# Eight-core attention and memory-trace block: split fp32 products replaced by plain fp32 products, with near constants moved to GpSimd and input loads reordered

### Which function is being tuned?

```python
def attention(query, key, value, braak_embed, braak_stages):
    q = query + braak_embed[braak_stages][..., None]
    attn = softmax(einsum('bsd,btd->bst', q, key))
    return einsum('bst,btd->bsd', attn, value)

def traces(x, ...):                      # 4 taus, T = 256, E = 256
    ctx = causal_ema(x, tau_ctx)         # h = alpha * h + b_t
    wg = sigmoid(einsum(concat([x, ctx]), Wg) + bg)
    gated = x * wg
    h1 = gelu(einsum(x, Wn1) + bn1)      # Wn1 has 64 rows
    mod = 0.5 + sigmoid(einsum(h1, Wn2) + bn2)
    traces = vmap(lambda tau, m: causal_ema(gated * m, tau))(tau_raws, mod)
    temporal = einsum('dbtc,dc->btc', traces, softmax(blend))
    gate = sigmoid(einsum(temporal, Wtemp) + btemp)
    soma = gelu(einsum(x, Wsoma) + bsoma)
    return layernorm(einsum(soma * gate, Wout)) * gamma + beta

x = x + attention(x, f, f, embed, stages)   # f: fside, [32, 256, 256] like x
x = x + traces(x, ...)
```

### What was edited?

- The low parts and their subtractions on VectorE and GpSimd are gone, with the copies on ScalarE that made the high parts. Attention, gates, context, the 64-row layer, the modulation product and soma use one plain fp32 matmul where there were three fp32r matmuls (two for the modulation).
- GpSimd makes twelve of the sixteen near constants' low parts (j = 4 to 15) instead of four, so VectorE makes four instead of twelve.
- Keys and x of both pairs are sent for earlier in the list of loads, and the weights later. The hidden weights come once, not twice.
- The context scan writes to its own SBUF tile and reads the copy `x2T` for the first pair.
- The order of steps on PE, ACT, DVE and POOL in the first third is changed; there are fewer `spin` steps, and the first attention of pair 0 precedes the second pair's scores.

```diff
-        WH, WL = (sb(n, [P, PARTS[2] + CT * D], F32R) for n in ("WH", "WL"))
-        def packed(at, tiles, n):
-            return [w[:, at:at + tiles * n].rearrange("p (t n) -> p t n", n=n) for w in (WH, WL)]
-        Wg = packed(0, 2 * CT, D)
-        Wn1 = packed(2 * CT * D, CT, P)
-        Ws = packed(PARTS[1], CT, D)
-        Wa = packed(PARTS[2], CT, D)
-        assert WC == 5 * CT * D + CT * P
+        PARTS = [0, 2 * CT * D + CT * P // 2, 3 * CT * D + CT * P // 2, WC]
...
-        ctxh, ctxl = (sb(n, [P, CT * NB * S], F32R) for n in ("ctxh", "ctxl"))
-        probTh, probTl = sb("probTh", [P, ST, NB, S], F32R), sb("probTl", [P, ST, NB, S], F32R)
+        x2T, x2T_even = sb("x2T", [P, CT, NB, S]), sb("x2T_even", [P, CT, 2, NB, S // 2])
+        contexts = sb("contexts", [P, 2, CT, NB, S])
+        probT = sb("probT", [P, ST, NB, S])
         mN = sb("mN", [P, NB * ST, NT])
         ms = sb("ms", [P, 2, N], F32R)
...
@@ -345,21 +324,21 @@
             load_xT(0)
             load_kT(0)
             load_xT(1)
+            load_kT(1)
             load_kn(0)
-            load_kT(1)
+            load_next_rows(xTs, x_chn, xT_in, 0)
             load_next_rows(kTs, f_chn, kT_in, 0)
-            load_next_rows(xTs, x_chn, xT_in, 0)
             load_xn(0)
             load_kn(1)
+            load_next_rows(xTs, x_chn, xT_in, 1)
             load_next_rows(kTs, f_chn, kT_in, 1)
-            load_weights(1)
             load_xn(1)
             load_weights(0)
-            load_next_rows(xTs, x_chn, xT_in, 1)
             load_rows()
             load_next(kns[1], f_pos[1], k_in[NB])
+            load_weights(1)
+            load_next(xns[1], x_pos[1], x_in[NB])
             load_weights(2)
...
+            def both_weights():
                 pool.wait_ge(w_in[0], 16)
-                wg = raw[0][:, 0:2 * CT * D].rearrange("p (h n) -> p h n", h=2)
-                pool.tensor_tensor(both_x, wg[:, 1, :], wg[:, 0, :], ALU.add).then_inc(c_wg, 1)
...
-            def next_keys_low():
-                pool.wait_ge(knh_sb, NB + 1)
-                pool.tensor_tensor(knl[:, :, :, :], kns[1], knh[:, :, :, :].bitcast(F32), ALU.subtract).then_inc(knl_pool, 1)
...
@@ -521,24 +458,23 @@
             clear_rows()
             constants()
             identity()
-            keys_low(0)
-            keys_low(1)
+            near_powers(4)
+            near_low(4)
+            near_powers(6)
+            near_low(6)
+            near_powers(8)
+            near_low(8)
+            first.residual_beta()
+            near_powers(10)
+            near_low(10)
             near_powers(12)
-            hidden_weights_low()
-            mods_weights()
-            first.residual_beta()
-            gate_weights_low(0)
-            soma_weights_low()
-            gate_weights_low(1)
-            gate_weights()
-            next_keys_low()
+            near_low(12)
             near_powers(14)
-            near_low(12)
             near_low(14)
+            both_weights()
             first.leaving(0)
             first.leaving(1)
             second.add(3)
-            both_weights_low()
             second.add(4)
             second.add(5)
             second.add(6)
...
@@ -702,33 +603,22 @@
                         act.activation(by_parity(soma[:, pr, t, :]), parity(tailP[:, t, :]), ACT.Gelu,
                                        bias=bsC[:, t:t + 1]).then_inc(soma_sb, 1)
-                def prob_high(b):
+                def keep_turned_prob(b):
                     need(act, pT_ps, (s + 1) * 2 + b + 1)
                     if s == 0:
                         act.wait_ge(att_ps, b + 1)
-                    act.copy(probTh[:, :, b, :], attP[:, b, :].rearrange("p (t s) -> p t s", t=ST)).then_inc(pT_sb, 1)
-                def x2_high(b):
+                    act.copy(probT[:, :, b, :], attP[:, b, :].rearrange("p (t s) -> p t s", t=ST)).then_inc(pT_sb, 1)
+                def keep_turned_x2(b):
                     need(act, x2T_ps, (s + 1) * 2 + b + 1)
                     if s < 0:
-                        act.copy(x2_plain[0][:, :, b], recP[:, b, :].rearrange("p (t s) -> p t s", t=CT)).then_inc(x2h_sb, 1)
+                        act.copy(x2T[:, :, b], recP[:, b, :].rearrange("p (t s) -> p t s", t=CT)).then_inc(x2T_sb, 1)
                     else:
-                        act.wait_ge(soma_ps, 2)
-                        act.wait_ge(g_dv, 2)
-                        act.copy(x2h[:, :, :, b], attP[:, b, :].rearrange("p (t i q) -> p t q i", t=CT, q=2)).then_inc(x2h_sb, 1)
-                def x2_whole(b):
-                    if s < 0:
-                        act.wait_ge(x2l_dv, b + 1)
-                    else:
-                        act.wait_ge(g_dv, CT)
-                        act.wait_ge(x2T_ps, NB + b + 1)
-                    act.copy(x2T[:, :, b], (recP if s < 0 else attP)[:, b, :].rearrange("p (t s) -> p t s", t=CT)).then_inc(x2T_sb, 1)
+                        act.copy(x2T_even[:, :, :, b], attP[:, b, :].rearrange("p (t i q) -> p t q i", t=CT, q=2))\
+                           .then_inc(x2T_sb, 1)
                 def tanh_rows(b):
...
                 def first_hidden_gelu():
                     act.wait_ge(h1_ps, NB)
-                    low = slice(0, P // 2)
-                    act.activation(nearP[0][low, :], nearP[0][low, :], ACT.Gelu, bias=bn1C[low, :]).then_inc(h1_act, 1)
...
-            def thrice(dst, l, r, first, last):
-                pe.matmul(dst, l[0], r[0], start=first, stop=False)
-                pe.matmul(dst, l[1], r[0], start=False, stop=False)
-                return pe.matmul(dst, l[0], r[1], start=False, stop=last)
-            def blocks(w, k, e):
-                return [v[:, k, e * P:(e + 1) * P] for v in w]
+            def product(dst, w, k, e, rhs):
+                return pe.matmul(dst, w[:, k, e * P:(e + 1) * P], rhs, start=(k == 0), stop=(k == CT - 1))
...
@@ -1065,11 +904,11 @@
                 def soma_sums(e):
                     if s == 0:
-                        pe.wait_ge(w_low[1], 1)
+                        pe.wait_ge(w_in[1], 16)
                     need(pe, g_dv, s * 2 + e + 1)
                     for k in range(CT):
-                        xs = [v[:, k] for v in x2_plain] if s == 0 else both(x2h, x2l, k)
-                        ins = thrice(tailP[:, e, :], blocks(Ws, k, e), xs, k == 0, k == CT - 1)
+                        xs = x2T[:, k].rearrange("p b s -> p (b s)") if s == 0 else x2T_even[:, k].rearrange("p q b i -> p (q b i)")
+                        ins = product(tailP[:, e, :], Ws, k, e, xs)
                     ins.then_inc(soma_ps, 1)
                 def turn_prob(b):
@@ -1118,13 +957,12 @@
                 def attend(b):
-                    need(pe, pTl_dv, (s + 1) * 2 + b + 1)
-                    need(pe, knl_pool, b + 1 if s < 0 else NB + 1)
+                    need(pe, pT_sb, (s + 1) * 2 + b + 1)
+                    pe.wait_ge(k_in[b if s < 0 else NB], 16)
                     for t in range(ST):
                         for k in range(ST):
-                            ins = thrice(attP[:, b, t * D:(t + 1) * D],
-                                         [v[:, k, b, t * P:(t + 1) * P] for v in (probTh, probTl)],
-                                         [v[:, b, k, :] for v in (knh, knl)], k == 0, k == ST - 1)
+                            ins = pe.matmul(attP[:, b, t * D:(t + 1) * D], probT[:, k, b, t * P:(t + 1) * P],
+                                            kns[pa][:, b, k, :], start=(k == 0), stop=(k == ST - 1))
                     ins.then_inc(att_ps, 1)
...
@@ -1153,58 +991,42 @@
                 def first_hidden(b):
+                    pe.wait_ge(w_in[0], 16)
+                    pe.wait_ge(x2T_sb, b + 1)
+                    for k in range(CT):
+                        ins = pe.matmul(nearP[0][0:P // 2, of(b)], Wn1[:, k, :], x2T[:, k, b],
+                                        start=(k == 0), stop=(k == CT - 1))
+                    ins.then_inc(h1_ps, 1)
+                def first_gates(b):
                     if b == 0:
-                        pe.wait_ge(c_wn1, 1)
-                    pe.wait_ge(x2l_dv, b + 1)
-                    low, up = slice(0, P // 2), slice(P // 2, P)
-                    dst = nearP[0][low, of(b)]
-                    for k in range(CT):
-                        h, l = (v[:, k, b] for v in x2_plain)
-                        pe.matmul(dst, Wn1[0][:, k, low], h, start=(k == 0), stop=False)
-                        pe.matmul(dst, Wn1[0][:, k, up], h, start=False, stop=False)
-                        ins = pe.matmul(dst, Wn1[0][:, k, low], l, start=False, stop=(k == CT - 1))
-                    ins.then_inc(h1_ps, 1)
...
                 def first_gates_context(b):
-                    if b == 0:
-                        pe.wait_ge(w_low[0], 2)
-                    pe.wait_ge(ctxl_dv, b + 1)
+                    pe.wait_ge(scan_dv, CT * (b + 1))
                     for e in range(CT):
```

(192 more changed lines are left out.)

134 lines of the change are left out of this document (30 added, 104 removed).

### Where does the old version spend its time?

How to read it: one execution, slowest core, us unless ns; L and a number is a source line. 1 busy time by engine, 2 the same in 40 slices (tenths; PEclk the granted TensorE clock), 3 DMA queues, 4 the chain that set the end, 5 groups by cost and what they waited for, 6 DMA issues and landing times.

```text
span 100.9 us, 1699 instructions; the slowest of 8 cores (98.4 to 100.9 us)
## 1 busy us (share of the span) xinstructions
PE 91.7 (91%) x525; PEld 75.8 (75%) x525; DVE 76.8 (76%) x164; ACT 53.5 (53%) x143; POOL 62.7 (62%) x67
## 2 busy tenths in 40 slices
PE   6999199999999999998999999999999999979920
PEld 2356176897898987787668999898988899967810
DVE  0762227989895999999998989887966995285791
ACT  5188752999999994099546736320570303004630
POOL 6000220358993939069989889798498988780440
PEclk9999957999999999999999999999999999999999
DMA  1677899989500000000000000000000000002044
GB/s 43 222 110 108 304 347 329 220 88 412 211 0 0 0 0 0 6 0 0 0 0 0 0 0 10 0 0 0 0 0 0 3 6 0 0 0 104 0 175 136
DMA packets 3632, 7.16 MB, mean 71 GB/s; under 512 B 418, under 2 KB 1064, under 8 KB 3624
## 3 DMA queue, kind: packets, MB, share of 16 engines
q1 hardware_dynamic: 3624, 7.06, 24.8%
HBM read 6.01 MB, written 1.05 MB: 70 GB/s over the span
## 4 chain that ended last, share of the span: by engine, by line
PE 55%; DVE 16%; DMA 8%; POOL 6%; issue 5%; ACT 3%; SPq 3%; POOLq 0%; DVEq 0%
PE nearP L1035 10%; DMA kT<-in_f_chn 8%; PE recP L1141 5%; POOL acc L472 5%; PE tailP L1096 4%; PE tailP L1052 4%; PE attP L1096 3%; PE attP L1052 3%; PE tailP L1280 3%; DVE prod L1558 3%; DVE x2n L1658 2%; DVE acc L1566 2%; PE nearP L1116 2%; DVE near L1525 2%; PE attP L1006 2%
## 5 line engine op out<-in xcount | busy, mean ns | idle before, releaser
L472 POOL TENSOR_TENSOR acc<-acc,prod 128x832 f32<-128x832 f32 (+12 forms) x26 | 28.7, 1104 | 5.9 <-POOL acc L472 2.9
L1558 DVE TENSOR_TENSOR prod<-nearP,gT 128x448 f32<-128x448 f32 (+11 forms) x44 | 21.4, 516 | 4.9 <-PE nearP L1035 4.5
L1035 PE MATMUL nearP<-ms,near 128*128 128x256 f32 (+4 forms) x64 | 18.2, 370 | 0.3 <-DVE ms L1688 0.2
L1035 PEld LDWEIGHTS nearP<-ms,near 128*128 128x128 f32 x64 | 10.7, 189 | 2.8 <-issue 0.8
L451 POOL TENSOR_TENSOR knl<-kn,knh 128x512 fp32r<-128x512 f32 x2 | 2.6, 1284 | 15.6 <-ACT knh L665 15.6
L973 PE MATMUL nearP<-still 128*128 128x512 bf16 x21 | 8.3, 539 | 1.0 <-DVE still L1460 1.0
L495 POOL TENSOR_TENSOR lv<-mN,leave 128x512 f32<-128x512 f32 x4 | 6.8, 1705 | 3.3 <-ACT mN L806 3.3
L1141 PE MATMUL recP<-gn,lv 128*128 128x256 f32 x32 | 8.0, 383 | 0.3 <-DVE Hw L1669 0.2
L625 ACT ACTIVATE near<-wrep,evenless 128x256 fp32r<-128x256 f32 x16 | 7.4, 520 | 0.0
L1052 PE MATMUL attP<-kT,xT 128*128 128x256 f32 x16 | 5.2, 486 | 2.1 <-DMA kT<-in_f_chn 2.1
L1141 PEld LDWEIGHTS recP<-gn,lv 128*128 128x128 f32 x32 | 5.7, 189 | 1.5 <-issue 0.6
(11 more groups left out here) (220 smaller groups left out, 273.8 us busy)
## 6 DMA issues: line engine op xcount, KB each, us to landing
prod<-in_weights SPq DMA_DIRECT2D x1, 640.0 KB, 9.0
xT<-in_x_chn SPq DMA_DIRECT2D x2, 256.0 KB, 4.4
kT<-in_f_chn SPq DMA_DIRECT2D x2, 256.0 KB, 5.7
kn<-in_f_pos SPq DMA_DIRECT2D x2, 256.0 KB, 8.0
y<-in_f_chn SPq DMA_DIRECT2D x2, 256.0 KB, 8.0
gT<-in_x_chn SPq DMA_DIRECT2D x2, 256.0 KB, 9.0
xn<-in_x_pos SPq DMA_DIRECT2D x2, 256.0 KB, 8.5
soma<-in_f_pos SPq DMA_DIRECT2D x1, 512.0 KB, 12.7
```

The source lines that it names most:

```text
L472: pool.tensor_tensor(d, d, src, ALU.add).then_inc(near_pool, 1)
L1035: ins = pe.matmul(p[:, at:at + CHN * k], near[:, j, t * P:(t + 1) * P], ms[:, pr, :].rearrange("p (c k) -> p c k", k=CH)[:, :, 0:k], start ...
L1558: dve.tensor_tensor(dst, src, gv, ALU.mult).then_inc(near_dv, 1)
```

### How fast was the old version?

| | before |
|---|---|
| time, median of 3 (lowest to highest) | 102.88 us (102.02 to 109.34) |
| profiled execution, time | 102.78 us |
| span of its slowest core (core 6) | 100.9 us |
| spans of the eight cores | 98.4 to 100.9 us |
| mean granted TensorE clock, core 6 / all cores | 0.983 / 0.964 to 1.0 |
| busy on core 6: PE, weight load, DVE, ACT, POOL | 91.7, 75.8, 76.8, 53.5, 62.7 us |
| chain that ended last, by engine | PE 55%, DVE 16%, DMA 8%, POOL 6%, issue 5%, ACT 3% |

### What did the forecast say?

Limits differ by stretch: VectorE from 35.7 to 49.4 us, TensorE from 49.4 to 81.5 us. Sum: 102.9 + 2.6 - 1.5 - 0.7 = 103.3 us, range 100.6 to 105.6 us.

### Faster or slower?

The kernel now needs 3.4% more time.

| | before | after |
|---|---|---|
| span of the profiled cores | 98.4 to 100.9 us | 103.0 to 107.0 us |
| cores with a granted clock of at least 0.995, over all executions: median span | 98.75 and 99.2 us (two chips, 24 and 28 cores) | 103.4 us (37 cores) |
| ratio of the times, after to before | | 1.034, 95% interval 1.020 to 1.047 |
| first near unit starts, profiled cores | 33.2 to 33.8 us (seven cores), 35.7 us (one) | 34.0 to 37.5 us |
| from there to the end of GpSimd's last add | 52.8 to 52.9 us on every core | 56.2 to 56.3 us on every core |

The kernel became slower by about 3.4%.

What follows compares the result with a forecast made beforehand.

Steps and rivals of the forecast that it cites:

- the early part: Up to the first near unit: removed low parts and earlier keys against some 2.2 us more on PE, net -0.7 us.
- the stretch limited by VectorE: From 35.7 to 49.4 us: two to three low parts go, PE has room for +1.4 us; counted -1.5 us.
- the one limited by TensorE: From 49.4 to 81.5 us: 24 dearer products +2.2 us, modulation about +0.4 us; together +2.6 us, all on the path.
- What was left out behind them: The last 19.4 us, said not to be touched by the change.
- The price for one product: On PE: plain fp32 costs 0.09 us more per 256 columns, four products taking 1.73 instead of 1.37 us.
- The gain from earlier keys: Early part: keys one load earlier start the second scores about 1 us sooner, maybe at full clock.
- The constants on GpSimd: Slow side: GpSimd's twelve constants could come late and hold up near units; slower by over 2% given 0.24.

### Why was the prediction wrong?

The main cause of the loss is the price of plain fp32 on TensorE. With three fp32r matmuls put back in the changed kernel, full-clock cores took 97.25 instead of 103.4 us. With plain products alone put into the kernel before, they took 103.55 instead of 98.75 us. Two edits in opposite directions give 6.1 and 4.8 us (on two chips the kernel before differed by 0.45 us). The forecast was 103.3 us, no change within 2%, with a range up to 105.6 us; the kernel was slower by 3.4% (2.0% to 4.7%), about 106 us.

By the prediction's own stretches, slowest core of the profile before to slowest core of the profile after, the early part was counted at -0.7 us and came to +1.9 us, the stretch limited by VectorE at -1.5 us and came to +0.2 us, and the one limited by TensorE at +2.6 us and came to +3.4 us. What was left out behind them grew by 0.6 us.

**The price for one product was right.** The prediction took 0.09 us more for each product of 256 columns. The trace of after has 1.73 us for four, and the trace of before had 1.37 us. The Trainium skill ("FP8 and Floating Point Precision", TensorE Precision Notes) says that true fp32 takes four passes through the array. The traces nearly agree: four plain products took 1.73 us, and four single fp32r matmuls 0.46 us (a third of 1.37 us), a factor of 3.8. The split by hand issues three.

**The early part failed, by the most.** The prediction let the removed low parts and hand-overs shorten the chain from the first pair's scores to the first near unit by more than the dearer products cost there, and counted -0.7 us. They shortened nothing. From the end of these scores to the first near unit the kernel before takes 19.8 to 20.0 us on six of eight cores, and the changed kernel with three fp32r matmuls 19.8 us on each of the four cores with the full granted clock there. With plain products it is 22.3 us on all eight cores, so the price is in full on this path, 2.5 us. The prediction also read one core, whose first near unit started at 35.7 us; the seven others of the same execution started theirs at 33.2 to 33.8 us.

**The gain from earlier keys was not there either.** The prediction expected keys one load earlier to start the first pair's second scores 1 us sooner, maybe at full clock. In the changed kernel one core still waited for these keys, until 11.55 us instead of 12.36 us, and then took 3.65 us for four products at half the granted clock. Over the eight cores the first pair's scores took 3.6 to 7.4 us in both kernels.

**A slack of the kernel before went away.** There, the first scores of two cores ended early, by 12.2 us, which gained nothing. A core whose first scores took 3.62 us started its near units at 33.54 us, and one where they took 5.38 us at 33.82 us: in the first, VectorE waited 1.3 us for the last load of x and added the bias at 21.5 us, and the second pair's scores waited for that. The change brings that load forward, and on all eight cores the near units follow the first scores by the same 22.3 us. So every delay in these scores passes through: 3.62 us of scores give 34.47 us, 5.38 us give 36.10 us, and 6.75 us give 37.38 us. The first pair's scores and the first near unit of before (core 1, with VectorE's wait, and core 5) in the timelines of TensorE and VectorE:

```profile
8.56 3.62 PE L1052 MATMUL attP<-kT,xT 128*128 128x256 f32 x16
...
21.46 0.69 DVE L1491 TENSOR_TENSOR gT<-tailP,gT 128x512 f32<-128x512 f32 x1 [1.28 <-DMA gT<-in_x_chn]
...
33.54 0.73 PE L1035 MATMUL nearP<-ms,near 128*128 128x512 f32 x2 [0.28 <-DVE ms L1688]
```

```profile
8.65 5.38 PE L1052 MATMUL attP<-kT,xT 128*128 128x256 f32 x16 [0.39 <-DMA kT<-in_f_chn]
...
33.82 0.73 PE L1035 MATMUL nearP<-ms,near 128*128 128x512 f32 x2 [0.23 <-DVE ms L1688]
```

of after (cores 6 and 3):

```profile
8.55 3.62 PE L891 MATMUL attP<-kT,xT 128*128 128x256 f32 x16
...
34.47 0.71 PE L874 MATMUL nearP<-ms,near 128*128 128x512 f32 x2
```

```profile
8.32 6.75 PE L891 MATMUL attP<-kT,xT 128*128 128x256 f32 x16 [0.69 <-DMA kT<-in_f_chn]
...
37.38 0.71 PE L874 MATMUL nearP<-ms,near 128*128 128x512 f32 x2
```

and of the changed kernel with three fp32r matmuls (core 4):

```profile
8.39 3.62 PE L903 MATMUL attP<-kT,xT 128*128 128x256 f32 x16
...
31.80 0.71 PE L886 MATMUL nearP<-ms,near 128*128 128x512 f32 x2
```

So the cores of one execution spread over 4.0 us in the changed kernel (103.0 to 107.0 us) where seven of eight lay within 0.9 us before, and the metric takes the slowest. A granted clock at half its full value in those matmuls is the lower of TensorE's two levels, 1.2 instead of 2.4 GHz. It fell there after TensorE had waited 0.4 to 2.2 us for keys or x; another core of the kernel before waited 2.0 us for keys and kept the full clock.

**The stretch limited by VectorE gave nothing.** The prediction counted -1.5 us between the first near unit and the third group of states products, since VectorE had 13.5 of 13.7 us busy and loses two to three low parts, and said that TensorE had room for 1.4 us of dearer products. TensorE was busy 12.97 of these 13.70 us, so its room was 0.7 us. What failed is that both terms were added as if the limit stayed with VectorE. Measured over the whole stretch: 13.7 to 13.8 us before, 13.9 to 14.0 us after. Up to the first states product it is 11.6 us before and 11.8 us after, 10.5 us with three fp32r matmuls, and 12.1 us with plain products in the kernel before. VectorE's relief is real (1.1 us), but TensorE has 11.70 of 11.70 us busy once it comes, and the dearer products take it all back.

**The stretch limited by TensorE was right, and not complete.** The prediction counted +2.6 us. From the first states product to the last add the kernel before takes 41.2 to 41.3 us, and with plain products alone 43.6 us: +2.3 us. The changed kernel takes 44.4 to 44.5 us. Most of the rest is a collision that the prediction did not see: VectorE's sum of 960 columns, SBUF to SBUF, took 3.27 us instead of 1.2 us, because GpSimd's residual plus beta had started first. With that step moved ahead the changed kernel took 102.7 instead of 103.7 us, and the stretch from the first near unit to the last add was 0.7 us shorter. The Trainium skill ("SBUF — State Buffer", SBUF: two separate sides) says that VectorE with two SBUF inputs and a GpSimd operation that reads SBUF take a shared port pair in turn, whoever starts first, for the whole instruction. The runs agree: whichever step started second was the one that grew, VectorE to 3.27 us in the changed kernel and GpSimd from 2.36 to 3.28 us in the kernel with plain products only.

**The constants on GpSimd did no visible harm.** The prediction had named them as the slow side. The near products of the stretch behind the first near unit had no wait on them in the chain of waits, and that stretch kept its length. Together with the residual plus beta they slowed two of VectorE's context scans (3.2 instead of 1.3 us on one core), off the path. They were not tried apart.

**What the rest of the change is worth.** Less work on VectorE, ScalarE and GpSimd, fewer hand-overs and earlier loads gave 1.5 us at the old price of a product (97.25 against 98.75 us) and 0.1 us at the new one (103.4 against 103.55 us), where TensorE's own work fills the path. The traces put the gain ahead of the first near unit, and there they point to the loads: that unit starts at 31.2 to 33.4 us with three fp32r matmuls, against 33.2 to 33.8 us on seven cores of the kernel before, while the chain from the first scores to it kept its 19.8 us. From the first near unit to the last add this kernel takes 53.0 us, against 52.8 us before; four context products on every second column cost it an estimated 1.3 us there that the kernel before does not pay. The loads were not tried alone.

### What carries over to other kernels?

Work taken off VectorE, ScalarE and GpSimd is worth what the next limit leaves: here over 18 us of their busy time went away, and 6 us of TensorE's time decided. Before the price and the relief of a stretch are added, ask which engine is the limit once both have happened. And read the events of all cores before one core's wait is counted as a cost: where a core has to wait for a later load, an earlier delay costs nothing, and a change that brings the load forward makes every earlier delay count. A chain from one event to another, read on all cores, shows what is left when such waits are out of it: here 19.8 us before and 22.3 us after.

### What did the runs show of the hardware that was not expected?

- A plain fp32 matmul of 256 columns took 0.43 us, in two records, and a group of three fp32r matmuls 0.34 us. Splitting into three parts by hand was the cheaper form on TensorE here, as long as the low parts are made off its path. With 512 columns a plain one took 0.86 us for a 128-row output and 0.93 us for a 64-row one.
- An fp32r matmul of 256 columns that read every second column of its moving operand took 0.23 us instead of 0.12 us. A plain fp32 one with the same operand took 0.46 us, hardly more than 0.43 us, so there the three-part split (0.70 us) was the dearer form.
- VectorE's 960-column sum took 1.16 us where it started ahead of the GpSimd step, and 3.27 us when a GpSimd step of 2.36 us had started 0.07 us ahead of it, which is nearly the sum of the two; a GpSimd step that started 0.09 us after the sum took 3.28 us.
- The time from the first near unit to the last add was the same within about 0.1 us on all cores of a kernel whose granted clock was full there, while their spans differed by up to 4 us: nearly all of the spread had arisen by the end of the first scores, 11.7 to 15.2 us into the span.
